# A graph layer on one core: the combine stage reads stored, turned rows instead of normalising and turning x again

### What does this kernel compute?

```python
xn = _layernorm(x, axis=-1)                       # x is 50000 x 256, 50000 edges
x = x + gnn(xn, edge_attr, edge_index, ...) + mix(xn, ...)
x = x + _layernorm(x) @ weight.T + bias

# mix: linear attention, 8 heads of 32
q = elu(xn @ wq + bq) + 1; k = elu(xn @ wk + bk) + 1; v = xn @ wv + bv
out = (q @ (k.T v)) / (q . k_sum + 1e-6) @ wo + bo
# gnn: messages along edges, a softmax over the edges of each target, a gated sum with a skip
```

### What does the change do?

attend stores the turned normalised rows, plus one, in a new table, from a third copy out of psT. combine loads them where it had normalised x, turned it and read the result from PSUM. The subtraction that gives xnT's low part goes from VectorE to GpSimd, the one that gives qnT's low part from GpSimd to VectorE, psN gets a second buffer, and the copy qnF is gone.

```diff
 # attend, sync
+                    near = st.back(1)
+                    if near.valid():
+                        near.wait(sp, F_copied, DC)
+                        sp.dma_start(K.turned(near.j), xnF[near.s][:].rearrange("p h c r -> p (h c r)")
+                                     ).then_inc(xT_out[near.s], 16)
 # attend, tensor: before the transposes into psT
                             pe.wait_ge(T_low, st.j * DC)
+                            pe.wait_ge(F_copied, st.j * DC)
 # attend, scalar: after the copies into xnT.high
+                        st.wait_dma_free(act, xT_out)
+                        for c in range(DC):
+                            dve_read = st.j * DC + c + 1
+                            act.wait_ge(T_low, dve_read)
+                            nc.scalar.activation(xnF[st.s][:, :, c, :], psT[c][:].rearrange("p (h r) -> p h r", h=2),
+                                                 ACT.Identity, bias=K.one[:]).then_inc(F_copied, 1)
 # combine, sync: load(st)
+                    st.wait_free(sp, S["Tl"], slots=4)
+                    sp.dma_start(xT[st.slot(4)][:].rearrange("p c r -> p (c r)"),
+                                 K.turned(half_unit(st)).rearrange("p (h f) -> h p f", h=2)[st.s]
+                                 ).then_inc(xT_in[st.slot(4)], 16)
 # combine, gpsimd: behind rs and mb
-                    if b.valid():
-                        b.wait(pool, S["Nh"])
-                        b.wait_free(pool, S["F"])
-                        nc.gpsimd.tensor_tensor(qnT[b.s].low[:], qnF[b.s][:], qnT[b.s].high[:], ALU.subtract
-                                                ).then_inc(S["Nl"], 1)
+                    if st.valid():
+                        st.wait(pool, S["Th"])
+                        nc.gpsimd.tensor_tensor(xnT[st.s].low[:], xT[st.slot(4)][:], xnT[st.s].high[:], ALU.subtract
+                                                ).then_inc(S["Tl"], 1)
 # combine, vector: fourth operation of the step
-                    if st.valid():
-                        st.wait(dve, S["Th"])
-                        nc.vector.tensor_tensor(xnT[st.s].low[:], psT[:], xnT[st.s].high[:], ALU.subtract
-                                                ).then_inc(S["Tl"], 1)
+                    if b.valid():
+                        b.wait(dve, S["Nh"])
+                        nc.vector.tensor_tensor(qnT[b.s].low[:], psN[b.s][:], qnT[b.s].high[:], ALU.subtract
+                                                ).then_inc(S["Nl"], 1)
 # combine, tensor
-                    if st.valid():
-                        st.wait(pe, S["xn"], HT)
-                        if not_first(st):
-                            pe.wait_ge(S["Tl"], st.j)
-                        turn(psT, xn[st.s], st).then_inc(S["T"], 1)
...
-                        if not_first(b):
-                            pe.wait_ge(S["Nh"], b.j)
-                        turn(psN, qn[b.s], b).then_inc(S["N"], 1)
+                        b.wait_free(pe, S["Nl"])
+                        turn(psN[b.s], qn[b.s], b).then_inc(S["N"], 1)
 # combine, scalar
-                        st.wait(act, S["T"])
+                        st.wait_dma(act, xT_in)
...
-                        nc.scalar.copy(xnT[st.s].high[:], psT[:]).then_inc(S["Th"], 1)
+                        nc.scalar.copy(xnT[st.s].high[:], xT[st.slot(4)][:]).then_inc(S["Th"], 1)
...
-                        nc.scalar.copy(qnF[b.s][:], psN[:]).then_inc(S["Nc"], 1)
-                        nc.scalar.copy(qnT[b.s].high[:], psN[:]).then_inc(S["Nh"], 1)
+                        nc.scalar.copy(qnT[b.s].high[:], psN[b.s][:]).then_inc(S["Nh"], 1)
...
-                    if st.ahead(1).valid():
-                        normalise(st.ahead(1))
```

More of the change, by code:

```diff
@@ L781, in attend @@
         xnT = [Split(t, f"at_xnT{s}", [P, DC, U]) for s in range(2)]
+        xnF = [t.sb(f"at_xnF{s}", [P, 2, DC, U // 2]) for s in range(2)]
         z1 = [t.sb(f"at_z1{s}", [P, T, D]) for s in range(2)]
@@ L803, in attend @@
         skip_added = t.sem("at_skip_added")
+        xT_out, F_copied = t.slots("at_xT_out"), t.sem("at_F_copied")
         ones_set, mr_done, xn_done, T_done, T_high, T_low, k_done, z_done, ex_done, phi_done, masked, acc_step = t.sems(
@@ L846, in body @@
                         sp.dma_start(edge_tiles(K.score_tab, late), sc[late.s][:]).then_inc(sc_out[late.s], 16)
+                    near = st.back(1)
[3 more added lines that the diff above has]
+                                     ).then_inc(xT_out[near.s], 16)
                 sweep(sp, NU, 6, 3, body, cycle=6, reach=2)
                 for s in range(2):
+                    sp.wait_ge(xT_out[s], 16 * (NU // 2))
                     sp.wait_ge(vj_out[s], 16 * (NU // 2))
@@ L1519, in combine @@
         ax = [t.sb(f"cb_ax{s}", [P, HT, C + GW]) for s in range(8)]
-        mr, xn = two("mr", [P, HT * 2]), two("xn", [P, HT, D])
+        xT = [t.sb(f"cb_xT{s}", [P, DC, HT * P]) for s in range(4)]
         xnT, qnT, xmT = [two_split(n, [P, DC, HT * P]) for n in ("xnT", "qnT", "xmT")]
-        qnF = two("qnF", [P, DC, HT * P])
         ex, pk, qn = two("ex", [P, HT, D]), two("pk", [P, HT, D]), two("qn", [P, HT, D])
@@ L1531, in combine @@
         nm, mb = two("nm", [P, HT]), two("mb", [P, HT])
-        stat_shifted = t.sem("cb_stat_shifted")
-        psT = t.psum("cb_psT", [P, DC, HT * P])
         psQ = [t.psum(f"cb_psQ{s}", [P, HT, D]) for s in range(2)]
-        psN = t.psum("cb_psN", [P, DC, HT * P])
+        psN = [t.psum(f"cb_psN{s}", [P, DC, HT * P]) for s in range(2)]
         psO = t.psum("cb_psO", [P, HT * P])
@@ L1541, in combine @@
         x_in, skip_in, agg_in = t.slots("cb_x_in", 8), t.slots("cb_skip_in", 8), K.agg_in
-        edge_in, y_out = t.slots("cb_edge_in", 4), t.slots("cb_y_out")
-        names = ("mr xn T Th Tl q ex phi pk nrm nre rn qn N Nc Nh Nl gs ge gb beta dif db o O Oh Ol F x1 bn mv ve rs "
+        edge_in, y_out, xT_in = t.slots("cb_edge_in", 4), t.slots("cb_y_out"), t.slots("cb_xT_in", 4)
+        names = ("Th Tl q ex phi pk nrm nre rn qn N Nh Nl gs ge gb beta dif db o O Oh Ol F x1 bn mv ve rs "
                  "xm M Mh Ml Y y nm mb").split()
@@ L1595, in body @@
                 def body(st):
-                    a, b, d = st.back(2), st.back(3), st.back(5)
+                    a, d = st.back(2), st.back(5)
                     if st.static and st.j == 0:
@@ L1713, in body @@
                                                 ).then_inc(S["Ol"], 1)
-                shifts = K.stat[:].rearrange("p u (t a) -> p u t a", a=2)[:, :, :, 1]
-                nc.vector.tensor_scalar(shifts, shifts, 1.0, None, ALU.add).then_inc(stat_shifted, 1)
                 sweep(dve, 2 * NU, 8, 8, body, cycle=8)
@@ L1794, in _ @@
             def _(act):
[L1795 to L1804, removed]
                 def body(st):
                     a, b, d, m = st.back(1), st.back(3), st.back(5), st.back(6)
-                    if st.static and st.j == 0:
-                        normalise(st)
                     if st.valid():
-                        st.wait(act, S["T"])
+                        st.wait_dma(act, xT_in)
                         st.wait_free(act, S["q"])
                         st.wait_free(act, S["Tl"])
-                        nc.scalar.copy(xnT[st.s].high[:], psT[:]).then_inc(S["Th"], 1)
+                        nc.scalar.copy(xnT[st.s].high[:], xT[st.slot(4)][:]).then_inc(S["Th"], 1)
                     if a.valid():
@@ L1852, in body @@
                                                  scale=beta[c.s][:, n:n + 1]).then_inc(S["db"], 1)
-                act.wait_ge(stat_shifted, 1)
                 sweep(act, 2 * NU, 8, 6, body, cycle=8)
@@ L1876, in __init__ @@
         self.pos_tab = dram("pos_tab", (N, LINE), I32)
+        self.xT_tab = dram("xT_tab", (NU, P, DC * U))
         self.score_tab, self.wgt_tab = dram("score_tab", (EP, H)), dram("wgt_tab", (WR, EP), BF16)
@@ L1910, in stat_at, with turned @@
         return self.stat[:, bass.ds(j, 1), :].rearrange("p a b -> p (a b)")
[L1912 to L1916, removed]
+    def turned(self, u):
+        if isinstance(u, int):
+            return self.xT_tab[u]
+        return self.xT_tab[bass.ds(u, 1), :, :].rearrange("a p f -> (a p) f")
     def cols_at(self, cols, j, lo=0, hi=None):
```

### Where does the old version spend its time?

One profiled execution on the slowest core, in us unless ns is written; L12 is line 12 of the kernel. 1 busy time (PEld: TensorE's weight loads), 2 busy tenths in 40 slices (PEclk: granted clock), 3 DMA queues, 4 the chain that ended last, 5 costly groups with the idle time before them and its releaser, 6 DMA issues. The chain is left out here.

```text
span 3254.8 us, 81190 instructions
## 1 busy us (share of the span) xinstructions
PE 2971.2 (91%) x19862; PEld 2681.2 (82%) x19862; DVE 2933.4 (90%) x8688; ACT 1962.3 (60%) x4144; POOL 2362.2 (73%) x2686
## 2 busy tenths in 40 slices
PE   1999999799999999999828869999999999999999
PEld 1766667688888888888715569999999999999998
DVE  4999999688888888888789969999999999999998
ACT  1767667222222222222237768888888888888886
POOL 2777777677777777777514458888888888888885
PEclk9999999899999999999969979999999999999999
DMA  3777777666666666666428843343444444444442
GB/s 121 245 252 256 253 255 245 207 194 194 194 193 190 190 190 191 195 193 189 124 90 267 271 124 119 119 119 117 119 119 119 119 119 119 119 119 119 119 119 79
DMA packets 331108, 543.82 MB, mean 167 GB/s; under 512 B 85654, under 2 KB 154990, under 8 KB 330930
## 3 DMA queue, kind: packets, MB, share of 16 engines
q1 hardware_dynamic: 274466, 435.32, 40.1%
q0 software_dynamic: 56448, 104.73, 14.4%
q10 hardware_dynamic: 144, 3.20, 0.2%
HBM read 330.13 MB, written 214.24 MB: 167 GB/s over the span
## 5 line engine op out<-in xcount | busy, mean ns | idle before, releaser
L862 POOL DMA_INDIRECT at_kv<-kv_tab,at_idx x392 | 398.4, 1016 | 120.1 <-issue 119.1
L1590 POOL DMA_INDIRECT cb_ax<-run_tab,cb_last_edge x392 | 385.9, 985 | 136.2 <-issue 114.9
L868 POOL DMA_INDIRECT at_qd<-q_tab,at_idx x392 | 373.5, 953 | 119.5 <-issue 112.2
L1058 ACT ACTIVATE at_ex<-at_z,minus_one 128x512 f32<-128x512 f32 x196 | 141.9, 724 | 435.1 <-DVE at_z L909 435.1
L1028 PE MATMUL at_acc<-at_xn,at_phi 128*128 128x257 f32 x1568 | 371.9, 380 | 0.0
L231 POOL DMA_INDIRECT pos_tab<-pj_number,pj_pos x294 | 291.6, 992 | 82.0 <-issue 51.6
L185 PE MATMUL at_psK<-mixks_high,at_xnT_low 128*128 128x386 f32 x784 | 297.8, 380 | 40.1 <-DVE at_z L909 39.6
L1028 PEld LDWEIGHTS at_acc<-at_xn,at_phi 128*128 128x128 f32 x1568 | 288.5, 190 | 32.7
L1843 ACT ACTIVATE cb_xm<-cb_x,cb_mb,cb_rs 128x256 f32<-128x256 f32 x392 | 214.6, 595 | 142.3 <-POOL cb_mb L1609 142.3
L186 PE MATMUL at_psK<-mixks_low,at_xnT_high 128*128 128x386 f32 x784 | 266.0, 339 | 0.0
L187 PE MATMUL at_psK<-mixks_high,at_xnT_high 128*128 128x386 f32 x784 | 265.9, 339 | 0.0
(11 more groups left out here) (293 smaller groups left out, 10862.8 us busy)
## 6 DMA issues: line engine op xcount, KB each, us to landing
pj_x<-in_x_dram SPq DMA_DIRECT2D x98, 512.0 KB, 3.3
kv_tab<-pj_pr SPq DMA_DIRECT2D x98, 512.0 KB, 2.7
at_x<-in_x_dram SPq DMA_DIRECT2D x98, 512.0 KB
cb_x<-in_x_dram SPq DMA_DIRECT2D x196, 256.0 KB, 2.7
out_dram<-cb_y SPq DMA_DIRECT2D x196, 256.0 KB
skip_tab<-at_skip SPq DMA_DIRECT2D x98, 258.0 KB, 3.4
cb_ax<-skip_tab SPq DMA_DIRECT2D x196, 129.0 KB, 3.0
q_tab<-pj_pr SPq DMA_DIRECT2D x98, 256.0 KB, 2.9
```

The costliest lines, as they stand in the source:

```text
L862: nc.gpsimd.indirect_dma_start(out=kv[st.slot(6)][:, n, :], out_offset=None, in_=K.kv_tab[:, :], in_offset=bass.IndirectOffsetOnAxis(ap=id ...
L868: nc.gpsimd.indirect_dma_start(out=qd[st.slot(6)][:, n, :], out_offset=None, in_=K.q_tab[:, :], in_offset=bass.IndirectOffsetOnAxis(ap=idx ...
L1590: nc.gpsimd.indirect_dma_start(out=ax[st.slot(8)][:, n, 0:C], out_offset=None, in_=K.run_tab[:, :], in_offset=bass.IndirectOffsetOnAxis(ap ...
```

### How long did it take before?

| what | value |
|---|---|
| time, median of 3 runs | 3255.55 us (3255.1 to 3261.73) |
| the profiled execution | 3256.74 us, its span 3254.8 us |
| busy share of the span | TensorE 91%, VectorE 90%, GpSimd 73%, ScalarE 60% |
| combine, 2400 to 2800 us, 59 half units | VectorE 398.96 us busy, TensorE 399.31, ScalarE 348.56, GpSimd 329.22 |
| DMA, 1000 to 1600 us (edge stage) | 65% of the engines' time, 188 GB/s |
| DMA, 2400 to 2800 us (combine) | 42%, 119 GB/s |

### What happened to the run time?

Slower: a run takes 20.8% more time than it did.

| | before | after |
|---|---|---|
| time, median | 3257.78 us (4 runs) | 3934.66 us (3926.6 to 3936.7, 4 runs) |
| ratio to before, 95% interval | | 1.2075 [1.2056, 1.2093] |
| profiled execution | 3256.74 us | 3936.7 us, its span 3935.0 us |
| granted clock over the span | 0.981 | 0.902 |
| first to last x + psF of combine | 1924.3 to 3240.8 us | 1936.8 to 3918.7 us |

The kernel is 21% slower. Of the 680 us between the spans, the combine loop takes 1981.9 - 1316.5 = 665 us. Everything ahead of its first x + psF takes 12.5 us, of which 8.1 are there at the end of the edge stage.

What follows compares the result with a forecast made beforehand. The prediction took a ring of waits between engines in combine, 9.5 us a step in place of 6.78, as the bound: 535 us more over 196 half units, plus 0 to 15 us in the edge stage; predicted 3,790 us, range 3,690 to 3,890.

Steps and rivals of the forecast that it cites:

- The ring: Combine: psQ, high part, VectorE's subtraction, nm, GpSimd's subtraction, next psQ take 9.5 us per step, not 6.78; 535 us more.
- The clock: Combine: a TensorE clock falling in the new gaps would lengthen the step further; no size of its own.
- VectorE's load stays: Combine: VectorE trades one 0.68 us subtraction for another; ScalarE loses 2.0 us a step, TensorE four transposes (0.39 us).
- The edge stage: Edge stage: GpSimd's unbroken gathers set the pace, ScalarE's added copies fit its idle time; 0 to 15 us more.
- The other side: Combine: relieved ScalarE delivers the high part before VectorE's slot, step stays 6.78 us, time about 3,250 us; doubted.

### Why the prediction had the cause right and the size wrong

The main cause of the 677 us: in combine, VectorE's subtraction for qnT's low part stands fourth in its step and waits for a high part that ScalarE has ready only 3.6 us after the step's psQ (TensorE's product with the query weights) began. With GpSimd's subtraction for xnT's low part behind nm, psQ, ScalarE, VectorE, GpSimd and psQ of the next step wait for each other in a ring of one turn per step. It takes 10.16 us, where VectorE's work takes 6.75. With that one instruction moved behind qn, and nothing else changed, the kernel took 3264.72 us in place of 3934.66. With GpSimd's subtraction moved ahead of rs and mb instead, a shorter ring was left, and the kernel took 3659.53 us.

**The ring (right).** The prediction named it, member by member, as 3.55 us from psQ to the end of the high part, 2.82 us from VectorE's subtraction to the end of nm, 2.99 us from there to the end of GpSimd's subtraction, and 0.15 us of hand-overs. In a turn at full clock the trace after has 3.62 us (2703.89 to 2707.51), 2.81 us (2707.55 to 2710.36), 2.65 us (to 2713.01) and 0.17 us: 9.25 us against 9.5. GpSimd's part is 0.34 us shorter: rs took 0.73 us and not the 0.85 us of the timeline before, it started sooner behind nm, and the subtraction started sooner behind mb. One member is named loosely: what GpSimd's rs waits for is ve, which ends 0.07 us ahead of nm (2710.29 against 2710.36 us), and mb, which needs nm, starts only at 2711.55, behind rs. The sum stays the same. With TensorE kept at full clock the mean turn was 9.08 us. The prediction took 9.5 us, and 535 us for the whole loop; measured are 195 x (9.08 - 6.75) = 454 us, so this term was 81 us too large.

**The clock (the step that failed).** The prediction put the ring's length together from durations at full clock and left the low clock to one clause, with no time of its own, inside a range that ended at 3,890 us. In the runs the low clock was worth 211 us. In each step TensorE now waits up to 2.7 us, 2.4 on average, for GpSimd; in a stretch of combine it is busy 308 of 400 us and the mean granted clock is 0.85. In 157 of 176 steps psQ, the transposes behind it or both run in part at 1.2 GHz. In one such step (0.50 in the window of its psQ) the matmuls start 0.21 us apart in place of 0.12, and the high part comes 4.88 us after psQ's start in place of 3.62. As psQ lies in the ring, all of that lengthens the step. With 20 matmuls per step added to fill that wait, whose results nobody reads, the clock was 1.00 and the kernel took 3722.29 us, 212 us less: 195 steps x (10.16 - 9.08) us. The sum with its terms as measured: 454 us for the ring, 195 x (10.16 - 9.08) = 211 us for the clock, 12.5 us before combine's first sum, together 677 us. That the miss is 145 us and not more is in part luck, as the ring term was too large and the clock term was missing.

The Trainium skill, in TensorE: Matmul & The Clock Gate, section HAM oscillation — how this bites in real kernels, describes a kernel whose TensorE waits between bursts and starts every burst at the low clock. The trace after agrees for most steps, but not all: 0.50 in a psQ behind a wait of 2.71 us, 1.00 in the psF and psY behind it, and full clock throughout in 19 of 176 steps. Nor does the low clock start with the burst there: the first 0.52 us of that psQ had 0.84.

**VectorE's load stays (right).** With the ring open, the changed work ran in 6.74 us per step, before's 6.75. So the work that the change takes away (ScalarE's busy time per step fell by 1.6 us, where the prediction added durations up to 2.0, and four transposes went from TensorE) brought nothing: neither was in what bounded the step.

**The edge stage (right).** 0 to 15 us were allowed for it; the last score of that stage (at_sc) came 8.1 us later. GpSimd's gathers still follow each other with only the gaps of their issue between them (mean 1039 ns for those of kv in one stretch, 1015 before), though the DMA share rose from 65 to 75%. In the runs of the variants that end came 4.2 to 13.7 us later than before, so this is a term of 4 to 14 us.

**The other side (did not happen).** It had ScalarE, relieved of 2.0 us, deliver the high part in time. ScalarE's idle time grew, but in front of operations that wait for another engine: 75.0 us in 40 steps before ex, which waits for psQ, and 154.9 us before xm, whose factor mb GpSimd makes behind nm. The high part ended 3.62 us after psQ began in a step at full clock, where 3.55 was read from the trace before. Relief of an engine does not help an operation that waits for another engine's result.

**What stays open.** Putting both subtractions back on their old engines gave 3288.05 us, 23 us more than leaving them swapped and moving only VectorE's. A longer VectorE subtraction explains it by size: the one for xnT's low part takes 781 ns in the mean there, the one for qnT's low part 678 ns where only VectorE's moved (both 2400 to 2800 us). That is 0.10 us of the 0.12 us per step between the two variants. It was read from the two traces; no run was made for it alone. Nor was a run made with the store alone, so the 12.5 us ahead of combine are not split further.

### What carries over to other kernels?

Ahead of an exchange of two operations between full engines, write down for each one which result it waits for and who waits for it, and follow that around the step: where they close a ring with one turn per step, the sum of one turn is a lower bound of the step, however idle the engines are. One instruction's place in one engine's order was worth 670 us here, while the work saved was worth nothing. And when a ring leaves TensorE with gaps like these (2.4 us on average in a 9 to 10 us step), put the matmuls inside the ring down at the low clock (0.21 against 0.12 us each here) as a term of the sum, not as a remark.

### What did the runs show of the hardware?

**The clock fell after a wait that seems short.** A TensorE that had run without pause for 6.5 us and then waited 2.7 us ran three matmuls at a mean clock of 0.84 and the next nine at 1.2 GHz, and was back at 2.4 GHz in psF and psY of the same step. Not every such wait did it: the psQ of 2703.89, behind a wait of 2.51 us, ran at full clock, the one of 2713.14 did not; in all, 157 of 176 steps had low clock in psQ or its transposes. With GpSimd's subtraction ahead of rs and mb the waits were shorter (1.9 us at most in 2400 to 2800 us) and the mean clock was 0.94 in place of 0.85. Where they were filled with matmuls to 0.2 us it was 1.00.

**VectorE's subtraction with two sources in SBUF gets longer while GpSimd's o runs.** In the variant with both subtractions on their old engines the same instruction took 0.94 us where GpSimd's o ran through its first 0.4 us, and 0.68 us where that o ended 0.1 us after it began:

```profile
2806.55 0.94 DVE L1680 TENSOR_TENSOR cb_xnT_low<-cb_xT,cb_xnT_high 128x512 fp32r<-128x512 f32 x1
...
2827.46 0.68 DVE L1680 TENSOR_TENSOR cb_xnT_low<-cb_xT,cb_xnT_high 128x512 fp32r<-128x512 f32 x1
```

```profile
2806.26 0.68 POOL L1643 TENSOR_TENSOR cb_o<-cb_dif,cb_ax 128x256 f32<-128x256 f32 x1
...
2826.85 0.69 POOL L1643 TENSOR_TENSOR cb_o<-cb_dif,cb_ax 128x256 f32<-128x256 f32 x1
```

The Trainium skill, in GPSIMD Engine Reference, section 1. Specifications, has GpSimd's way into SBUF shared with VectorE, with contention where a VectorE instruction has two inputs in SBUF. These lines agree with it, and so do all 196 steps of that trace: the subtraction takes 0.68 us in the mean where o overlaps it by less than 0.1 us (76 steps), 0.82 us at 0.1 to 0.3 us (90 steps) and 0.94 us beyond (30 steps). In the kernel before, where the same subtraction reads psT in PSUM, o overlaps it about as long (0.21 us in the mean against 0.22), and it takes 0.67 to 0.69 us whatever the overlap. So loading into SBUF what VectorE had read from PSUM has a price of its own on a full VectorE, even if the load itself is hidden.
